# Reordered weight loads, residuals added on TensorE, norms read from PSUM, and a branch taken before its warm-up

### What does this kernel compute?

```python
x = x + 0.5 * moe(layernorm(x))        # stage m0: soft mixture of 16 experts, 64 slots each, hidden 256
x = x + linear_attention(layernorm(x)) # stage la: elu+1 features, 16 heads of 8
x = x + 0.5 * moe(layernorm(x))        # stage m1: the same weights as m0
x = x + 0.5 * ffn(layernorm(x))        # stage f0: 128 -> 2*512 (silu gate) -> 512 -> 512 -> 128, ternary weights
x = x + favor(layernorm(x))            # stage fa: random-feature attention, 16 heads, 32 features
x = x + 0.5 * ffn(layernorm(x))        # stage f1: the same weights as f0

# moe(x): x = layernorm(x)*g + b
#   logits = x @ slots.T ; dispatch = softmax over tokens ; combine = softmax over slots
#   s = dispatch.T @ x ; h = gelu(s @ Wg + bg) * (s @ Wu + bu) ; return combine @ (h @ Wd + bd)
```

### What does the change do?

Five things. (1) The third gate/up load is queued ahead of the first down load. (2) After la, f0 and fa the sum with the old rows is made in PSUM: TensorE multiplies the identity with the old rows (plus bias) ahead of the last product; the next stage's moments and scaling read PSUM, and ScalarE copies the sum to `x` later (`keep_rows`). (3) The last four combines of a mixture are ordered by token tile, and VectorE takes a tile's moments right behind its sum. (4) The two products `qk_feat`, needed only in fa, are made one in the middle of la and one behind the projection; ScalarE's scans of `ffw` and the first copy of `qk_feat` now stand ahead of its copies of `la_ot`. (5) In f0 and f1 TensorE reads the flag and branches first, and multiplies zeros inside the branch; the counts of such products change.

```diff
-LOADS = (("up", 0), ("up", 1), ("down", 0), ("up", 2), ("down", 1))
+LOADS = (("up", 0), ("up", 1), ("up", 2), ("down", 0), ("down", 1))
-QK_BANKS = ((0, 6), (1, 3))
+QK_BANKS = (0, 1)
+X_BANK = {"la": (6, 7), "f0": (0, 1), "fa": (4, 5)}
-WARM = {"start": 14, "tokens": 6, "rows": 4, "slots": 2, "m0": 10, "la_kv": 2, "la_sums": 3, "la": 0, "m1": 10, "f0": 4, "fa_sums": 3, "fa": 8}
+WARM = {"start": 14, "tokens": 6, "rows": 4, "slots": 2, "m0": 10, "la_sums": 2, "la": 5, "m1": 10, "f0": 4, "fa_sums": 2, "fa": 9}
+            def residual(st, i, rows):
+                pe.matmul(ps[:, X_BANK[st][i], 0:D], ident, rows, start=True, stop=False, skip_group_check=True)
...
-                combine(ST - 4)
-                combine(ST - 3, (0,))
-                combine(ST - 2, (0,))
-                combine(ST - 1, (0,))
-                combine(ST - 3, (1,))
-                combine(ST - 2, (1,))
-                combine(ST - 1, (1,))
-                keep_clock(2, WARM[st])
+                for i in range(PER):
+                    for t in range(ST - 4, ST):
+                        combine(t, (i,))
+                if st == "m0":
+                    keep_clock(2, WARM[st])
...
-                keep_clock(0, WARM["la_kv"])
+                features_of(0)
...
-                keep_clock(0, WARM["la_sums"])
+                keep_clock(1, WARM["la_sums"])
+                pe.wait_ge(sem(f"{st}_xbias"), 1)
+                for i in range(PER):
+                    residual(st, i, x_bias[:, 0, i, :])
...
-                    pe.matmul(ps[:, 7 * i, 0:D], la_ot[:, half(i)], lt("wproj"), start=True, stop=True).then_inc(sem(f"{st}_projected"), 1)
-                for k, bank in QK_BANKS:
-                    pe.matmul(ps[:, bank, :], lt("wqk_rows")[:, k * D:k * D + D], lt("proj_bd"), start=True, stop=True).then_inc(sem("qk_feat_ps"), 1)
-                keep_clock(1, WARM[st])
+                    pe.matmul(ps[:, X_BANK[st][i], 0:D], la_ot[:, half(i)], lt("wproj"), start=False, stop=True, skip_group_check=True)\
+                        .then_inc(sem(f"{st}_projected"), 1)
+                features_of(1)
+                keep_clock(2, WARM[st])
...
+                    keep_clock(2 if st == "f0" else 3, WARM[BEFORE[st]])
                     turn_tokens(st, (6, 7))
...
+                            if st == "f0" and layer == 1 and name == "hi" and k in (1, 2):
+                                pe.wait_ge(*reached(f"{st}_whole1", k))
+                                residual(st, k - 1, x[:, k - 1, :])
...
+            def keep_rows(st, i):
+                before = BEFORE[st]
+                act.wait_ge(*reached(f"{st}_z", i + 1))
+                act.copy(x[:, i, :], ps[:, X_BANK[before][i], 0:D]).then_inc(sem(f"{before}_x"), 1)
...
-                for i in range(PER):
-                    act.wait_ge(sem(f"{st}_oturned"), i + 1)
-                    act.copy(la_ot[:, half(i)], ps[:, 2 + i, 0:P]).then_inc(sem(f"{st}_ot"), 1)
+                def features_of(k):
+                    act.wait_ge(sem("qk_feat_ps"), k + 1)
+                    act.mul(qk_feat[:, k, :], ps[:, QK_BANKS[k], :], QK_SCALE).then_inc(sem("qk_feat"), 1)
                 act.wait_ge(sem("ld_ffw"), 16)
                 for u in range(CHECKS_LA):
                     low_halves(u)
-                for k, bank in QK_BANKS:
-                    act.wait_ge(sem("qk_feat_ps"), k + 1)
-                    act.mul(qk_feat[:, k, :], ps[:, bank, :], QK_SCALE).then_inc(sem("qk_feat"), 1)
+                features_of(0)
+                for i in range(PER):
+                    act.wait_ge(sem(f"{st}_oturned"), i + 1)
+                    act.copy(la_ot[:, half(i)], ps[:, 2 + i, 0:P]).then_inc(sem(f"{st}_ot"), 1)
+                features_of(1)
...
                 for i in range(PER):
                     dve.wait_ge(*reached(f"{st}_combined", i + 1))
                     dve.reciprocal(zcol[:, i:i + 1], ps[:, 6 + i, D:D + 1]).then_inc(sem(f"{st}_zcol"), 1)
                     dve.wait_ge(*reached(f"{st}_zcol", i + 1))
                     dve.scalar_tensor_tensor(x[:, i, :], ps[:, 6 + i, 0:D], zcol[:, i:i + 1], x[:, i, :], ALU.mult, ALU.add).then_inc(sem(f"{st}_x"), 1)
+                    moments(STAGES[STAGES.index(st) + 1], i)
...
-                dve.wait_ge(sem(f"{st}_xbias"), 1)
-                for i in range(PER):
-                    dve.wait_ge(sem(f"{st}_projected"), i + 1)
-                    dve.tensor_tensor(x[:, i, :], ps[:, 7 * i, 0:D], x_bias[:, 0, i, :], ALU.add).then_inc(sem(f"{st}_x"), 1)
```

More of the change, by code:

```diff
@@ L380, in moe_tensor @@
                         pe.wait_ge(sem("slot_tV" if k % 2 else "slot_tA"), k // 2 + 1)
-                    if st == "m1" and k == 3:
-                        pe.wait_ge(sem("qk_feat"), 2)
+                    if st == "m1" and k < 2:
+                        pe.wait_ge(sem("qk_feat"), k + 1)
                     for h in range(2):
@@ L508, in moe_tensor @@
                 down(ST - 1)
-                combine(ST - 4)
-                combine(ST - 3, (0,))
-                combine(ST - 2, (0,))
-                combine(ST - 1, (0,))
-                combine(ST - 3, (1,))
-                combine(ST - 2, (1,))
-                combine(ST - 1, (1,))
-                keep_clock(2, WARM[st])
+                for i in range(PER):
[3 more added lines that the diff above has]
+                    keep_clock(2, WARM[st])
             def linear_attention_tensor(st):
+                def features_of(k):
+                    pe.matmul(ps[:, QK_BANKS[k], :], lt("wqk_rows")[:, k * D:k * D + D], lt("proj_bd"), start=True, stop=True).then_inc(sem("qk_feat_ps"), 1)
                 turn_tokens(st, (0, 7))
@@ L605, in ffn_tensor @@
                     for i in range(PER):
-                        mm = pe.matmul(ps[:, i, 0:D], act_whole[:, 2, k, half(i)], ffw[:, H2 + k * D:H2 + k * D + D], start=k == 0, stop=k == HK - 1)
+                        mm = pe.matmul(ps[:, i, 0:D], act_whole[:, 2, k, half(i)], ffw[:, H2 + k * D:H2 + k * D + D],
+                                       start=k == 0 and st == "f1", stop=k == HK - 1, skip_group_check=True)
                         if k == HK - 1:
@@ L680, in favor_tensor @@
                 keep_clock(3, WARM["fa_sums"])
+                pe.wait_ge(sem(f"{st}_xbias"), 1)
+                for i in range(PER):
+                    residual(st, i, x_bias[:, 1, i, :])
                 for i in range(PER):
@@ L685, in favor_tensor @@
                     pe.wait_ge(sem(f"{st}_ot"), i + 1)
-                    pe.matmul(ps[:, 4 + i, 0:D], fa_ot[:, half(i)], fw[:, 3 * D:4 * D], start=True, stop=True).then_inc(sem(f"{st}_projected"), 1)
-                keep_clock(3, WARM[st])
+                    pe.matmul(ps[:, X_BANK[st][i], 0:D], fa_ot[:, half(i)], fw[:, 3 * D:4 * D], start=False, stop=True, skip_group_check=True)\
+                        .then_inc(sem(f"{st}_projected"), 1)
             for st in STAGES:
@@ L754, in moe_scalar @@
                     tokens_out(0)
+                    for i in range(PER):
+                        keep_rows(st, i)
                 for k in range(BANKS_L):
@@ L806, in linear_attention_scalar, with features_of @@
                 act.copy(la_v[:, :, 0:D], ps[:, 7, 0:SEQ].rearrange("p (i c) -> p i c", i=PER)).then_inc(sem(f"{st}_v"), 1)
+                def features_of(k):
+                    act.wait_ge(sem("qk_feat_ps"), k + 1)
+                    act.mul(qk_feat[:, k, :], ps[:, QK_BANKS[k], :], QK_SCALE).then_inc(sem("qk_feat"), 1)
+                act.wait_ge(sem("ld_ffw"), 16)
+                for u in range(CHECKS_LA):
+                    low_halves(u)
+                features_of(0)
                 for i in range(PER):
@@ L809, in linear_attention_scalar @@
                     act.copy(la_ot[:, half(i)], ps[:, 2 + i, 0:P]).then_inc(sem(f"{st}_ot"), 1)
-                act.wait_ge(sem("ld_ffw"), 16)
-                for u in range(CHECKS_LA):
-                    low_halves(u)
-                for k, bank in QK_BANKS:
-                    act.wait_ge(sem("qk_feat_ps"), k + 1)
-                    act.mul(qk_feat[:, k, :], ps[:, bank, :], QK_SCALE).then_inc(sem("qk_feat"), 1)
+                features_of(1)
             def ffn_scalar(st):
                 for i in range(PER):
+                    if st == "f1":
+                        keep_rows(st, i)
                     act.wait_ge(*reached(f"{st}_zturned", i + 1))
@@ L886, in _, with rows_ready, rows_of_x, moments @@
         def _(dve):
-            def normalise(st):
-                go = Steps(f"{st}_moments")
-                a, b = (1.0 + LN_EPS, LN_EPS * LN_EPS) if st[0] == "m" else (1.0, LN_EPS)
-                for i in range(PER):
[L893 to L901, removed]
+            def rows_ready(st, i):
+                before = BEFORE[st]
+                if before not in X_BANK:
+                    return sem(f"{before}_x"), i + 1
```

(28 more changed lines are left out.)

### Where does the old version spend its time?

How to read it: one execution, slowest core, us unless ns; L and a number is a source line. 1 busy time by engine, 2 the same in 40 slices (tenths; PEclk the granted TensorE clock), 3 DMA queues, 4 the chain that set the end, 5 groups by cost and what they waited for, 6 DMA issues and landing times.

```text
span 136.8 us, 2323 instructions; the slowest of 8 cores (133.9 to 136.8 us)
## 1 busy us (share of the span) xinstructions
PE 123.0 (90%) x833; PEld 85.4 (62%) x833; DVE 78.6 (57%) x230; ACT 74.8 (55%) x187; POOL 14.9 (11%) x30
## 2 busy tenths in 40 slices
PE   6998999855999998799999999978997999979993
PEld 2356885322789475288833588758995557548992
DVE  0775882882442754759549853748526686648321
ACT  3155967750062052749597985038964358328960
POOL 1464000000020320520000000120002200020000
PEclk9999999998699999999999999999999999999999
DMA  4999999999999995000000000000000000000001
GB/s 141 246 295 302 302 309 311 339 318 356 357 338 331 338 343 210 0 0 5 0 0 0 0 0 5 5 0 7 0 0 0 0 7 0 0 5 5 0 0 38
DMA packets 2029, 16.80 MB, mean 123 GB/s; under 512 B 224, under 2 KB 736, under 8 KB 992
## 3 DMA queue, kind: packets, MB, share of 16 engines
q1 hardware_dynamic: 1584, 13.73, 32.0%
q0 software_dynamic: 144, 2.62, 5.5%
q10 hardware_dynamic: 288, 0.26, 0.6%
HBM read 16.49 MB, written 0.13 MB: 122 GB/s over the span
## 4 chain that ended last, share of the span: by engine, by line
PE 51%; DMA 21%; DVE 10%; ACT 8%; POOL 3%; issue 2%; SPq 2%; POOLq 0%; DVEq 0%
DMA w_up<-in_w_up 21%; PE ps L575 12%; PE ps L472 6%; PE ps L484 6%; PE ps L336 6%; PE ps L445 5%; PE ps L620 3%; PE ps L606 3%; PE ps L409 3%; ACT disp_t L708 2%; ACT silu_out L825 2%; ACT comb L721 1%; POOL rstd_f L277 1%; SPq L264 1%; ACT L765 1%
## 5 line engine op out<-in xcount | busy, mean ns | idle before, releaser
L445 PE MATMUL ps<-w_up,slots_t 128*64 128x512 f32 x64 | 16.4, 635 | 3.8 <-DMA w_up<-in_w_up 3.1
L342 PE MATMUL ps<-zeros 128*128 128x512 bf16 x68 | 18.7, 421 | 1.2 <-DVE zeros L969 1.2
L1012 DVE SCALAR_TENSOR_TENSOR gate_up<-ps,rz_s,w_up 128x512 f32<-128x512 f32 x16 | 11.5, 746 | 8.6 <-PE ps L445 8.6
L575 PE MATMUL ps<-act_hi,ffw_hi 128*128 128x256 f32 x64 | 12.2, 291 | 0.7 <-ACT act_hi L829 0.7
L342 PEld LDWEIGHTS ps<-zeros 128*128 128x128 bf16 x68 | 7.1, 107 | 8.8 <-issue 3.0
L777 ACT COPY hmid_t<-ps 128x256 f32<-128x256 f32 x16 | 5.1, 372 | 11.6 <-PE ps L336 11.6
L445 PEld LDWEIGHTS ps<-w_up,slots_t 128*64 128x64 f32 x64 | 4.4, 138 | 10.9 <-issue 10.6
L575 PE MATMUL ps<-act_lo,ffw_hi 128*128 128x256 f32 x64 | 10.8, 277 | 0.0
L575 PEld LDWEIGHTS ps<-act_hi,ffw_hi 128*128 128x128 f32 x64 | 9.4, 188 | 1.8 <-ACT act_hi L829 1.1
L1095 DVE TENSOR_TENSOR act_lo<-act_whole,act_hi 128x256 fp32r<-128x256 f32 x16 | 6.8, 423 | 5.1 <-ACT act_whole L844 4.6
L472 PEld LDWEIGHTS ps<-w_down,hmid_t 128*64 128x64 f32 x128 | 8.0, 148 | 2.7 <-issue 2.6
(11 more groups left out here) (183 smaller groups left out, 222.2 us busy)
## 6 DMA issues: line engine op xcount, KB each, us to landing
w_up<-in_w_up SPq DMA_DIRECT2D x1, 3072.0 KB, 15.3
w_up<-in_w_up SPq DMA_DIRECT2D x2, 1536.0 KB, 24.3
ffw<-in_ffw SPq DMA_DIRECT2D x1, 2816.0 KB, 45.3
w_down<-in_w_down SPq DMA_DIRECT2D x2, 1280.0 KB, 28.0
ffw_hi<-in_ffw POOLq DMA_DIRECT2D x1, 2560.0 KB, 15.3
late<-in_late SPq DMA_DIRECT2D x1, 1186.0 KB, 34.7
disp<-in_slot_embeds SPq DMA_DIRECT2D x2, 256.0 KB, 4.0
first<-in_first ACTq DMA_DIRECT2D x1, 194.5 KB, 3.3
```

Source lines behind the costliest of these rows:

```text
L342: pe.matmul(ps[:, bank, :], zeros[:, 0:P], zeros[:], start=True, stop=True, skip_group_check=True)
L445: mm = pe.matmul(ps[e * SLOTS:e * SLOTS + SLOTS, 4 + t % 2, :], slots_t[:, t * P + e * SLOTS:t * P + e * SLOTS + SLOTS], w_up[:, t, e * 2 ...
L575: return pe.matmul(ps[:, 4 * layer + o, 0:SEQ], w[:, at:at + P], view(part[:, layer, k, :]), start=k == 0 and part is act_hi, stop=k == HK ...
L1012: dve.scalar_tensor_tensor(gate_up[:, t % LEAD, :], ps[:, 4 + t % 2, :], rz_s[:, t:t + 1], w_up[:, t, UP_BIAS:], ALU.mult, ALU.add)\
```

### How fast was the old version?

| | |
|---|---|
| time, median of 3 runs | 136.99 us (135.91 to 138.88) |
| profiled execution | 138.56 us; span of its slowest core (core 4) 136.8 us |
| spans of the 8 cores | 134.1, 135.4, 135.9, 134.6, 136.8, 134.3, 133.9, 134.5 us |
| mean granted clock of the 8 cores | 1.0, 0.987, 0.987, 1.0, 0.988, 1.0, 1.0, 1.0 |
| TensorE busy | 123.0 us (90%) |
| VectorE / ScalarE / GpSimd busy | 78.6 / 74.8 / 14.9 us |
| the chain that ended last | PE 51%, DMA 21%, DVE 10%, ACT 8%, POOL 3%, issue 2% |

### What was predicted before the run?

It took TensorE in m0 as bound by the weight stream and la by the `ffw` load; from 137.0 it took savings of 2.1 us (0.5 + 0.5 + 0.55 + 0.25 + 0.3) and added 0.7 for the clock: 135.6 us, range 133.6 to 137.4.

### Did it help?

Change in run time: +6.1%.

The changed kernel takes 1.061 times the kernel before (95% interval 1.048 to 1.075): 145.5 us against 137.7 us beside it (median of 6). That is the time of two of its six runs; in the other four, cores of one or both dies were granted only 0.86 to 0.88 of the clock and the time was 153.0 to 155.1 us. The profiled execution took 145.5 us, and its eight cores have spans of 139.8 to 143.7 us, where they had 133.9 to 136.8.

The account below looks back on a forecast made before the run.

Parts of the forecast that it names:

- the clock in the linear attention: In la, TensorE's idle of near 3 us may cost its clock again, for about 0.7 us.
- the branch: At the start of f0 and f1: no cost in the sum; 0.5 us per stage only in the slower case.
- the forecast's worst case: Clock falls from la through the start of m1 on every core, both feed-forward stages start 0.5 us later: 138 us.
- The first mixture ends earlier: In m0, the third gate/up load lands some 4 us sooner, so m0 ends about 2.6 us earlier.
- The new combine order saves one GpSimd power, 0.56 us: At the end of m0, the reordered combines save one GpSimd power, 0.56 us.
- The hidden power: At the end of m1, hiding one power was to save about 0.55 us.
- The linear attention gives the gain back: In la, `la_ot` copies wait for `ffw` and start no sooner than 53.2; of 3.2 us some 0.5 is left.
- The warm-up behind the branch delays both feed-forward stages by 0.5 us each: In f0 and f1, zeros behind the branch cost 0.5 us per stage; counted only in the 138 us case.
- The sums in PSUM: Savings of 0.49 us at the end of la, 0.25 net in f0 and 0.3 in fa.

### Why was the prediction wrong?

The forecast was 135.6 us, a little faster, with 8% for slower by over 2%. The kernel is 6% slower (145.5 us against 137.7).

**The main cause: two waits of TensorE, each followed by its lower clock.** One is in the linear attention, where ScalarE now waits for the feed-forward weights before it copies what TensorE needs. With the copies put back ahead of that wait the kernel took 141.2 us. The other is at the start of the last feed-forward stage, where the jump over the unused branch lands in a block of instructions that has to be fetched first. With that taken away too, by a cut in code that is never run, it took 136.5 us. In the forecast's own terms two terms failed: the clock in the linear attention, put at 0.7 us, and the branch, which the sum put at nothing and the forecast's worst case at 0.5 us a stage. Together the two waits are worth 9.0 us, and what is left of the change is 0.8% faster than the kernel before (ratio 0.992, 0.987 to 0.997).

**The first mixture ends earlier: right in the path, not in the size.** The forecast took 2.6 us off the wait for weights. The last combines end at 41.12 us where they ended at 45.17 on the slowest core before, and at 42.90 on a core whose clock had not fallen (core 3): 4.1 us and 1.8 us. The clock, which fell behind that wait on three of the eight cores before, now fell on none.

**"The new combine order saves one GpSimd power, 0.56 us": wrong.** From the end of the last combine to the start of the second tile's transpose, it took 2.88 us in the first mixture and 2.86 in the second before (core 3), and 2.74 and 2.80 after. The gain is 0.14 and 0.06 us. VectorE takes the first tile's moments before it looks at the second tile's sum: in the second mixture it begins with the second at 89.32, though TensorE was done at 88.90. The hidden power was paid for with a later start.

**The linear attention gives the gain back through ScalarE's wait for the feed-forward weights: right, and in size for the copies.** The forecast had them start no sooner than 53.2, against 53.70 before; they start at 53.63. **What it made of TensorE's idle was too small.** It allowed 0.7 us for the clock, less than half of the 1.7 us at which it put the same fall in the first mixture. From the start of the copies to the start of the last transpose of the next stage's rows it took 57.38 - 53.70 = 3.7 us before and 5.4 us after (59.00 - 53.63), though an addition of 0.49 us had gone from that path. The mean granted clock was 0.56, and five products with zeros, new at that place, took 2.34 us at it. The rows were ready at 57.16, the transposes began at 58.79. On the two cores of the changed kernel that kept the full clock there, the same path with the same zeros took 3.3 us: the fallen clock cost 2.1 us, three times what was allowed. With the copies ahead of the wait, the idle fell from 4.2 to 0.25 us, the zeros ran at full clock, and the rows were turned 5.6 us sooner.

**"The warm-up behind the branch delays both feed-forward stages by 0.5 us each" stood only as the way to the other side, and was mis-sized by a factor of ten in the last stage.** In the sum the branch cost nothing, and no reason was given. In the kernel before nothing showed at it: the transposes behind it waited for VectorE alone. That was true of that program's layout only. The changed kernel moved code about by some tens of instructions, and TensorE waited 3.90 us between the last product of the attention and the first of the zeros, and then did the nine zeros at a granted clock of 0.55 in 3.80 us, with the rows ready since 122.36 and the transposes begun at 127.69: 5.3 us, where 0.5 was allowed. In the first feed-forward stage the same branch cost 0.16 to 0.38 us ahead of the zeros, and the last transpose still waited for VectorE.

That the place of the code does it, and not the branch, was shown from both sides. With an unexecuted part of an earlier branch cut, the wait was 0.7 to 1.0 us on all eight cores, and the time fell from 141.2 to 136.5 us, with ScalarE's copies ahead of their wait in both. With 40 unexecuted instructions added to the kernel before, it idled 2.0 to 2.6 us behind its zeros, and took 140.6 instead of 137.8 us. The Trainium skill, "Runtime: NRT & Kernel Launch", section "Instruction fetch mechanics", says that instructions come in blocks of 16 KiB (256 of them), fetched one after the other, and that a taken branch whose target lies outside the present two blocks must wait for a fetch. This case's traces agree: a fetch is one packet of 0.02 MB, and in the changed kernel one begins 1.0 to 1.3 us after the attention's last product on every core, inside TensorE's idle. By a count of TensorE's instructions, the jumps that waited on all cores land on the 2457th or a later one, and those that land on the 2421st or an earlier one held two cores at most. The wait was 3.7 to 4.4 us from the last product to the next, against 0.7 to 1.0 us when the code was at hand. Moving the zeros behind the branch then took away what could have hidden it: with the zeros put back ahead of the flag's read, the changed kernel took 142.8 us, and 1.8 to 2.3 us of the wait still showed.

**The sums in PSUM gave less than forecast.** At the end of the linear attention 0.49 us was forecast. From the second transpose of its rows to that of the next stage's it took 9.33 us before, and 9.10 with ScalarE's copies ahead of the wait: 0.23 us. For the first feed-forward stage 0.25 us was forecast. From the second transpose of its rows to that of the next stage's it took 15.44 to 15.56 us before, on the eight cores, and 15.40 to 15.48 after: 0.03 us on the medians, not clear of the spread. The scaling that reads PSUM takes 0.41 us, not 0.35. From the second attention to the last feed-forward stage 0.3 us was forecast, and 0.2 us was lost even with both waits taken away (15.8 to 15.9 us against 15.6). There the zeros behind the branch hold the rows back: from the attention's last product (114.76) to both transposes (117.39) it is 2.6 us, where the kernel before has 2.0 to the first and 2.6 to the second.

### What carries over to other kernels?

When a branch jumps over a long unused body, look at where it lands: look for an idle of the engine right behind the jump, and in the DMA view for an instruction fetch that begins inside that idle. Keep filler work ahead of the branch, and look again after every edit that adds or removes instructions in front of it, run or not. When work is moved up in an engine's queue, look for what it waits on, and put nothing with a late load ahead of a short copy that another engine is waiting for. And a wait of TensorE costs more than its length when filler products at the lower clock stand between it and the real work: here, behind 3.9 us of idle, nine of them took 3.8 us, and the rows were 5.3 us late.

### What did the runs show of the hardware that was not expected?

- A jump to code not at hand held TensorE for 3.65 to 4.41 us on every core of the changed kernel. The fetch itself, on the slowest, begins about 1.1 us after the last product (121.3 after 120.16), its packet takes about 1 us, and TensorE starts again at 124.05.
- Twenty products (40 instructions) that are never run, in front of the last feed-forward stage of the kernel before, made it 2.0% slower (0.9 to 3.1%).
- With the branch 40 to 80 instructions (an estimate) behind the start of its block, two of eight cores waited 3.4 and 3.6 us and the others about 1 us. On those others the fetch of an instruction block had begun 1.4 to 2.0 us before the attention's last product ended; on the two it began 0.7 us after. With the copies ahead of the wait as well it was one core, 3.3 us, and in other runs other cores. At 110 to 150 instructions the fetch had begun 5.1 us before or earlier and no core waited. Why some cores are late stays open.
- The granted clock fell to its lower level (means of 0.55 and 0.56) behind an idle of 4.5 us with 0.35 us of work in it and behind one of 3.8 us. In the linear attention of the changed kernel it fell on a core that had waited 2.77 us, and stayed full on one that had waited 2.80 us. With both waits taken away it was 0.999 to 1.0 on all cores of the profiled execution; in four of the ten runs one core had 0.987.
